# Masked attention scores written back into PSUM by the operation that takes their row maximum

## The diff under test

The masked scores are written over the scores that they come from, in PSUM. The four slots in the SBUF tensor `probs0` are no longer written, and the wait of unit u for the maxima of older units, which kept a slot from being rewritten too early, goes. Inside the loop over batches such a wait is a computed value, a wait for 1 and a wait for that value.

```diff
                 for u in units:
                     (heads, t), ps = heads_of(u), bank("scores", u)
                     settled_wait(dve, "scores_done", b, u + 1)
-                    if u >= 4:
-                        settled_wait(dve, "maxed", b, 2 * u - 6)
                     for k, h in enumerate(heads):
                         keys = (t + 1) * P
-                        slot = probs0[:, u % 4, k * SEQ:k * SEQ + keys]
-                        dve.tensor_tensor_reduce(slot, ps[:, k * SEQ:k * SEQ + keys],
+                        head = ps[:, k * SEQ:k * SEQ + keys]
+                        dve.tensor_tensor_reduce(head, head,
                                                  mask[:, 2 * P - keys:2 * P], 1.0, LOWEST, ALU.add, ALU.max,
                                                  maxima[:, t * HEADS + h:t * HEADS + h + 1]).then_inc(S["maxed"], 1)
```

## The computation

```python
q = rope(rms_norm(layernorm(x))); k = rope(rms_norm(ctx)); v = ctx
scores = jnp.einsum('bgnqd,bgkd->bgnqk', qg, k) * scale
causal = jnp.tril(jnp.ones((T, T), bool))
scores = jnp.where(causal, scores, -1e30)
attn = jax.nn.softmax(scores, axis=-1)
out = jnp.einsum('bgnqk,bgkd->bgnqd', attn, v)
x = x + tanh(g_xattn) * (out @ w_out.T)
# then: x = x + tanh(g_ffn) * (layernorm(x) @ W.T + bias + delta of the 4 chosen adapters)
```

## Baseline

| | |
|---|---|
| median of 3 runs | 493.42 us (493.22 to 494.35) |
| the profiled execution's own time | 493.81 us |
| its span | 492.1 us |
| TensorE (PE) busy | 431.2 us, 88% of the span |
| VectorE (DVE) busy | 389.6 us, 79% |
| ScalarE (ACT) busy | 153.0 us, 31% |
| GpSimd (POOL) busy | 119.1 us, 24% |
| granted TensorE clock, mean | 0.989 |

### Profiler output for the unedited kernel

The page is one execution under the profiler, slowest core; times in us unless marked ns, Lnnn a source line. Parts: engine busy times, 40 slices in busy tenths (PEclk is TensorE's granted clock), DMA queues, the critical chain, the costliest instruction groups (busy, mean ns, idle before and its releaser), DMA issues. The chain is left out here.

```text
span 492.1 us, 8506 instructions
## 1 busy us (share of the span) xinstructions
PE 431.2 (88%) x2678; PEld 333.8 (68%) x2678; DVE 389.6 (79%) x1129; ACT 153.0 (31%) x295; POOL 119.1 (24%) x128
## 2 busy tenths in 40 slices
PE   0256769999899989999899989998999989899997
PEld 0143238857796579758886679757984889567875
DVE  6979988879896989789996989698987964595062
ACT  0443421371027301460137102640137013610320
POOL 4475652050113112130305012220205020500100
PEclk9999897999999999999999999999999999999999
DMA  6775253012511152104311252105300341000001
GB/s 220 295 175 217 88 131 97 3 55 59 147 52 55 24 130 101 55 0 107 106 44 53 56 129 71 55 3 134 120 3 1 85 131 44 2 2 30 14 1 43
DMA packets 23445, 38.59 MB, mean 78 GB/s; under 512 B 4672, under 2 KB 11968, under 8 KB 23424
## 3 DMA queue, kind: packets, MB, share of 16 engines
q1 hardware_dynamic: 21888, 33.74, 24.7%
q10 hardware_dynamic: 1152, 4.19, 2.2%
q0 software_dynamic: 384, 0.39, 0.4%
HBM read 18.25 MB, written 4.19 MB: 46 GB/s over the span
## 5 line engine op out<-in xcount | busy, mean ns | idle before, releaser
L1113 POOL TENSOR_SCALAR_AFFINE_SELECT probs<-probs 128x512 f32<-128x512 f32 x64 | 53.2, 862 | 129.0 <-ACT probs L689 128.9
L861 DVE CUSTOM_DVE_ANT_0 probs<-bank,const 128x128 f32<-128x128 f32 (+1 forms) x256 | 74.5, 352 | 9.9 <-PE bank L442 8.4
L689 ACT ACTIVATE probs<-bank 128x512 f32<-128x512 f32 x96 | 50.9, 676 | 25.1 <-PE bank L503 25.1
L713 ACT ACTIVATE probs<-bank 128x512 f32<-128x512 f32 x32 | 19.1, 597 | 119.0 <-PE bank L416 119.0
L442 PE MATMUL bank<-k_stack,q_stack 96*128 96x256 f32 x256 | 40.7, 307 | 7.6 <-PEq L438 6.6
L442 PEld LDWEIGHTS bank<-k_stack,q_stack 96*128 96x128 f32 x256 | 37.1, 209 | 9.6 <-PEq L438 7.6
L416 PE MATMUL bank<-yT_hi,w_a_hi 128*128 128x256 f32 x256 | 42.1, 287 | 0.5 <-DVE maxima L861 0.2
L416 PE MATMUL bank<-yT_hi,w_a_lo 128*128 128x256 f32 x256 | 41.5, 285 | 0.0
L416 PE MATMUL bank<-yT_lo,w_a_hi 128*128 128x256 f32 x256 | 41.2, 283 | 0.0
L1122 POOL TENSOR_TENSOR r_rms<-r_rms,minus_half 128x1 f32<-128x1 f32 x16 | 8.8, 548 | 125.2 <-DVE r_rms L972 125.2
L779 ACT CAST yT_hi<-bank 128x512 fp32r<-128x512 f32 x16 | 9.4, 586 | 93.9 <-PE bank L427 93.9
(11 more groups left out here) (129 smaller groups left out, 829.6 us busy)
## 6 DMA issues: line engine op xcount, KB each, us to landing
q_stack<-vecs SPq DMA_DIRECT2D x96, 128.0 KB, 2.3
x_next<-in_x SPq DMA_DIRECT2D x8, 512.0 KB, 3.6
x_res<-in_x SPq DMA_DIRECT2D x8, 512.0 KB, 3.4
out<-x_out SPq DMA_DIRECT2D x16, 256.0 KB, 2.0
k_stack<-roped SPq DMA_DIRECT2D x84, 32.0 KB, 1.9
probs<-in_weights ACTq DMA_DIRECT2D x3, 512.0 KB, 8.6
ctx_next<-in_ctx SPq DMA_DIRECT2D x8, 128.0 KB, 3.3
in_yT<-in_weights ACTq DMA_DIRECT2D x2, 512.0 KB, 6.9
```

The source lines that it names most:

```text
L689: nc.scalar.activation(to, bank("st", u)[:, :], ACT.Exp).then_inc(S["exp_done"], 1)
L713: nc.scalar.activation(squares[:, 2 * v:2 * v + 2, :], ps, ACT.Square).then_inc(S["squared"], 1)
L861: dve.tensor_tensor_reduce(slot, ps[:, k * SEQ:k * SEQ + keys], mask[:, 2 * P - keys:2 * P], 1.0, LOWEST, ALU.add, ALU.max, maxima[:, t * ...
L1113: pool.affine_select(out=block_, in_=block_, compare_op=ALU.is_ge, fill=0.0, base=0, pattern=[[0, GROUP], [1, P]], channel_multiplier=-1). ...
```

## On the chip

The edit cost 0.86% of the run time.

The changed kernel takes 497.92 us (median of 4 runs, 497.63 to 498.13) against 493.59 us (493.22 to 494.35) for the kernel before: a ratio of 1.0086, with a 95% interval of 1.0068 to 1.0103. It is slower by 4.3 us.

A forecast was written before the change was run, and what follows sets the result against it. The prediction took TensorE and VectorE together to bound the scores stage. With an unchanged pace and dropped waits saving more likely 0.3 us than the 1.6 us at most, it forecast 493.1 us, range 490.5 to 497.5 us.

The forecast's parts named there:

- The pace stays: Mask-and-maximum operations on VectorE: writing PSUM keeps the 0.35 us from start to start, as end latency is already hidden.
- The dropped waits are worth next to nothing: Unit starts on VectorE: dropping waits saves 0.1 to 0.4 us a batch, at most 1.6 us overall, more likely 0.3 us.
- The way to the other side: VectorE's PSUM writes cost 60 ns per operation, 1.9 us a batch; kernel 502 us; chance of slower by over 0.2% 0.28.
- 0.8 us of slack: Middle batch: 0.66 us idle at the norms copy and 0.15 us of pause take up some of the slower pace.
- 16.48 us of 17: Scores stage of a middle batch: VectorE busy 16.48 of 17 us, so a slower VectorE soon holds TensorE up.
- the likeliest case: Whole kernel: time within 0.2% of before, chance 0.45, with 493.1 us predicted.

## Looking back

### Why the prediction was wrong

**The main cause.** VectorE writing its result into PSUM, where it wrote into SBUF, adds 37 ns to nearly every distance between the 256 mask-and-maximum operations: they follow each other at 0.25 us (128 columns) and 0.38 us (256 columns) in place of 0.213 and 0.345 us. In each of five middle batches TensorE had already waited 0.25 to 0.39 us for the maxima of unit 7 (the eighth of the 16 units of two heads each) before it could reuse that unit's PSUM bank, and it waits for all that is added up to there. With 36 columns fewer for each operation, which brings the pace back to 0.345 us with the result still in PSUM, the kernel took 494.86 us against 494.02 us, so the pace makes four fifths of the loss of 4.3 us (497.92 against 493.59 us). With the old waits put back and the result still in PSUM the loss stayed (497.82 us), so it is the destination and not the dropped waits.

**"The pace stays": this step failed.** The prediction argued that a row lasts 418 ns while operations follow each other every 345 ns, so that latency at the end of an operation is hidden, also that of a PSUM write. The overlap was real for a write into SBUF and could not be carried over to another destination. The row grew to 464 ns, the accumulator row behind it from 82 to 140 ns, and the start of the next operation moved by 37 ns. The price does not grow with the length: 128 further columns still add 0.132 us, as before. It is paid by an operation that starts right behind another one that wrote PSUM: the first of a group, behind an operation that wrote SBUF, kept its 0.29 us and its distance of 0.21 us. The Trainium skill's page "PSUM — Partial Sum Buffer", section Specifications (TRN2), says that ScalarE and VectorE can access PSUM in parallel at full bandwidth as long as there is no bank collision. VectorE's unchanged rate of 1.03 ns a column agrees with it; the loss lies in the fixed part of an operation.

**"The dropped waits are worth next to nothing": right.** With the waits put back and the result still in PSUM the kernel took 497.82 us, against 497.92 us without them. Each of them asked for the maximum of an operation seven places back. They did make pauses: four operations of the last group took 1.18 us with them and 0.99 us without, within the 0.1 to 0.4 us a batch that the prediction estimated. This came where TensorE does not wait for VectorE, so the time kept none of it.

**The way to the other side was the one that happened, with its sizes off.** The prediction gave 502 us for it, from 60 ns for each operation, 0.8 us of slack used up and 1.1 us a batch in 8 batches. The 60 ns were 37 ns. The slack was not the one that counts: it was read behind the last maximum and before the norms, but TensorE is held earlier, at the bank of unit 7, where there was none. With the first eight units alone in PSUM, five middle batches took 2.54 us more than before, with the last eight alone 0.43 us, with all of them 2.98 us. The first group's 8 x 37 ns = 0.3 us do not pass on one for one: VectorE's next operations there are held beside GpSimd's pass over `x_out` in any case. And not all 8 batches pay: the last one, which rotates no queries, kept its 53.10 us, and in the second TensorE's distance over this place kept its 3.8 us. A middle stage lost 0.51 us and not 1.1 us.

**A term that the prediction lacked.** VectorE's normalisation of the next queries starts beside a GpSimd operation of 2.4 to 2.7 us. (Part of the 16.48 us of 17 in which VectorE was busy, from which the prediction argued, was time held there: a pair of multiplications that takes 0.76 us by itself took 2.84 us.) Before, it was 0.13 us ahead and finished in 0.54 us; after, it started 0.24 us behind and took 2.44 us, and the pair of multiplications behind it went from 2.84 to 0.76 us. On balance VectorE's next maximum starts 3.39 us after the GpSimd operation and not 3.21 us. With the 0.27 us that the second group's eight operations lost by their pace, from 2.22 to 2.49 us, these 0.18 us give 0.45 us, close to the 0.43 us by which TensorE's fourth group of scores moved away from its third. (Two smaller terms cancel: against TensorE's scores the GpSimd operation starts 0.06 us earlier, and the accumulator row of the last maximum is 0.06 us longer.) The run with 36 columns fewer, at the old pace, shows this share by itself: in the four middle batches where GpSimd held the normalisation, this distance still grew by 0.16 to 0.24 us, and in the fifth, where the normalisation started 0.25 us ahead, it shrank by 0.12 us. The Trainium skill's page "SBUF — State Buffer", section Who interferes with whom, says that VectorE and GpSimd share a pair of SBUF ports as an exclusive lock and that issue order decides who is held; here the trace agrees for the change from 0.54 to 2.44 us once GpSimd was first, but with VectorE ahead by only 0.07 us its row was long as well, 2.75 us.

The terms for one middle stage, from the traces of before and after: 0.43 us from the third to the fourth group of scores and 0.08 us over the other three distances. Five such batches with their surroundings make 3.0 us; the first batch, from scores to the transpose of the maxima, adds 0.68 us (11.15 against 10.47 us). The rest of the 3.8 us between the two spans lies in the start of the kernel, where the traces differ by half a microsecond either way, and is left open.

**The range.** 490.5 to 497.5 us missed 497.92 us by 0.4 us; it was cut too close to the likeliest case for a destination that no row of the kernel had shown.

### What to carry to other kernels

Where a VectorE result is thrown away, let it go to SBUF: a PSUM destination cost 37 ns here for each operation that followed another one directly, at 128 as at 256 columns and in the bank that was read as in another, so short operations pay the most. Before trusting a slack, find the first place where the other engine waits for the one that slows down; slack behind that place protects nothing. A wait for work that is long done cost at most a short pause of its own engine here, and dropping it paid nothing, as no other engine waited at that place.

### What the runs showed of the hardware that was not expected

- The fixed price of a PSUM destination on VectorE: 0.250 against 0.213 us and 0.382 against 0.345 us from start to start. It was the same in the bank that is read and in another. An operation that started behind an SBUF write, or that a wait had held back, kept the old length (0.29 to 0.30 and 0.43 us) and the old distance to the next.
- The accumulator row of such an operation took 140 ns after a PSUM write and 82 ns after an SBUF write.
- A VectorE operation of 0.54 us took 2.75 us when a GpSimd operation started 0.07 us after it, and 0.54 us when it started 0.13 us after it.
- Computed waits at nearly each operation inside the loop, with the result in PSUM in both, took the kernel from 1.0077 (waits at each unit from the fifth on) to 1.0122 of the kernel before, with pauses of up to 0.2 us between operations.
